# First stage: value bias by a 128-row product, low parts by adding loads, inverse table and one high part placed earlier

## The edit

The kernel no longer replaces channel 0 by ones. The bias of `v` comes from one more product per chunk, with 128 rows of which rows 0 and 32 are used; the bias of `u` is added by the activation from a small column tile `bu_sb`. `uv_lo` and `wr_lo` are made by a negated copy on POOL and a DMA that adds the source to it. `conv_out` of three of the four entries goes from DVE to ACT, the order of the first stage changes on PE, ACT and DVE, two of the five steps of each reciprocal root are merged, `lagw` is loaded in two pieces, `uv` comes ahead of the second tile of `x`, and `w1` is issued once both low parts are in. The load of `inv_hl` is issued, in two pieces, before POOL waits for the spectrum. `y_high(1, 1)` stands ahead of `w1_high(4)` and `w1_high(5)`.

```diff
@@ sync: order of the loads
-            sp.dma_start(lagw_sb[:], lagw).then_inc(lagw_in, 16)
+            sp.dma_start(lagw_sb[:, 0:2 * P], lagw[:, 0:2 * P]).then_inc(lagw0_in, 16)
             sp.dma_start(xt[0][:], x[:, 0:NB, :]).then_inc(x_in[0], 16)
-            sp.wait_ge(zeroed, 3)
-            sp.dma_start(row_sb[0:1], rows).then_inc(rows_in, 16)
+            sp.dma_start(uv_sb[16:P], uv[16:P]).then_inc(uv_in, 16)
+            sp.dma_start(uv_sb[1:16], uv[1:16]).then_inc(uv_in, 16)
+            sp.dma_start(uv_sb[0:1], uv_first[1:2]).then_inc(uv_in, 16)
+            sp.dma_start(lagw_sb[:, 2 * P:M_END], lagw[:, 2 * P:M_END]).then_inc(lagw_in, 16)
             for t in range(1, T):
                 sp.dma_start(xt[t][:], x[:, NB * t:NB * t + NB, :]).then_inc(x_in[t], 16)
-            sp.dma_start(uv_sb[:], uv).then_inc(uv_in, 16)
-            sp.dma_start(uv_first_sb[:], uv_first).then_inc(uv_first_in, 16)
+            sp.dma_start(lag_table[:], lag_dft).then_inc(lag_dft_in, 16)
+            sp.dma_start(bu_sb[:], uv[0:1, 0:CH].rearrange("o (c p) -> p (o c)", p=P),
+                         allow_slow_non_contiguous=True).then_inc(bu_in, 16)
+
+            sp.wait_ge(uv_lo_done, 16)
+            sp.wait_ge(wr_lo_done, 16)
             for h in range(4):
                 sp.dma_start(w1_raw[:, 2 * h:2 * h + 2], w1[:, 2 * h:2 * h + 2]).then_inc(w1_in[h], 16)
-                if h == 0:
-                    sp.dma_start(lag_table[:], lag_dft).then_inc(lag_dft_in, 16)
@@ gpsimd
-            pool.dma_start(fwd_hl[:], fwd_parts).then_inc(fwd_hl_in, 16)
-            pool.wait_ge(uv_in, 16)
-            pool.wait_ge(uv_first_in, 16)
-            pool.tensor_tensor(uv_sb[:], uv_sb[:], uv_first_sb[:], ALU.subtract).then_inc(uv_less, 1)
...
-            pool.wait_ge(net_hw, 5)
-            pool.tensor_copy(wr_hi, lagw_sb[:, M_R:M_R + CH]).then_inc(wr_done, 1)
-            pool.wait_ge(wr_done, 1)
-            pool.tensor_tensor(wr_lo, lagw_sb[:, M_R:M_R + CH], wr_hi.bitcast(F32), ALU.subtract).then_inc(wr_done, 1)
-            pool.wait_ge(uv_hi_done, 1)
-            pool.tensor_tensor(uv_lo[:], uv_sb[:], uv_hi[:].bitcast(F32), ALU.subtract).then_inc(uv_lo_done, 1)
+            pool.wait_ge(vb_in, 32)
+            pool.tensor_copy(vb_pad[0:1], vb_sb[0:1]).then_inc(vb_split, 1)
+            pool.tensor_scalar(vb_pad[LOW_ROW:LOW_ROW + 1], vb_sb[LOW_ROW:LOW_ROW + 1], -1.0, None, ALU.mult
+                               ).then_inc(vb_split, 1)
+            pool.wait_ge(vb_split, 2)
+            pool.dma_start(vb_pad[LOW_ROW:LOW_ROW + 1], vb_sb[LOW_ROW:LOW_ROW + 1], accum_op=ALU.add
+                           ).then_inc(vb_done, 16)
+            pool.wait_ge(uv_in, 48)
+            pool.tensor_scalar(uv_lo[:], uv_sb[:], -1.0, None, ALU.mult).then_inc(uv_neg_done, 1)
+            pool.wait_ge(uv_neg_done, 1)
+            pool.dma_start(uv_lo[:], uv_sb[:], accum_op=ALU.add).then_inc(uv_lo_done, 16)
+            pool.tensor_copy(uv_hi[:], uv_sb[:]).then_inc(uv_hi_done, 1)
+            pool.wait_ge(x_in[1], 16)
+            pool.dma_start(fwd_hl[:], fwd_parts).then_inc(fwd_hl_in, 16)
+            pool.wait_ge(lagw_in, 16)
+            pool.tensor_scalar(wr_lo, lagw_sb[:, M_R:M_R + CH], -1.0, None, ALU.mult).then_inc(wr_neg_done, 1)
+            pool.wait_ge(wr_neg_done, 1)
+            pool.tensor_copy(wr_hi, lagw_sb[:, M_R:M_R + CH]).then_inc(wr_hi_done, 1)
+            pool.dma_start(wr_lo, lagw_sb[:, M_R:M_R + CH], accum_op=ALU.add).then_inc(wr_lo_done, 16)
...
+            pool.wait_ge(g_mm, 2)
+            for rows_of in (slice(0, EVEN_ROWS), slice(EVEN_ROWS, HALF)):
+                pool.dma_start(inv_hl[rows_of], inv_parts[rows_of]).then_inc(inv_in, 16)
             pool.wait_ge(rows_in, 16)
             pool.wait_ge(spec_done, 1)
             pool.tensor_tensor(spec[0:1, 0], spec[0:1, 0], row_sb[0:1, R_BR:R_BR + CH], ALU.add).then_inc(spec_bias, 1)
-            pool.wait_ge(g_mm, 2)
-            pool.dma_start(inv_hl[:], inv_parts).then_inc(inv_in, 16)
@@ tensor
             def v_chunk(k):
...
+                pe.matmul(o, two_ones[:], vb_pad[:], start=True, stop=False)
+                pe.matmul(o, th, uv_hi[:, CH:2 * CH], start=False, stop=False)
                 pe.matmul(o, th, uv_lo[:, CH:2 * CH], start=False, stop=False)
                 pe.matmul(o, tl, uv_hi[:, CH:2 * CH], start=False, stop=True).then_inc(v_mm, 1)
@@ tensor: order
-            net_bias(1, 0)
+            keep_busy(2)
             centred(0)
-            net_bias(1, 1)
+            for h in range(2):
+                net_bias(1, h)
+            variance(0)
             for h in range(2):
                 net_mean(2, h)
-            net_last(0)
-            variance(0)
-            net_last(1)
+            for h in range(2):
+                net_last(h)
+            keep_busy(2)
+            spread_rstd(0)
+            keep_busy(2)
             for h in range(2):
                 net_last_bias(h)
             centred(1)
-            keep_busy(3)
             net_last_scale()
-            keep_busy(6)
-            spread_rstd(0)
-            keep_busy(3, 4, ident)
             variance(1)
+            v_chunk(0)
+            v_chunk(1)
             lag_spectrum(0)
             lag_spectrum(1)
-            for k in range(GROUPS):
-                v_chunk(k)
+            v_chunk(2)
+            v_chunk(3)
             spread_rstd(1)
             spectrum(0)
@@ scalar
+            def conv_out(t, b):
+                g = NB * t + b
+                act.wait_ge(conv_done, g + 1)
+                act.activation(ht[t][:, b, 0], sc[t][:, b, K - 1:K - 1 + HALF], ACT.Identity, scale=coef[:, 2, g:g + 1]
+                               ).then_inc(h_done[t], 1)
+                act.activation(ht[t][:, b, 1, ::-1], sc[t][:, b, K - 1 + HALF:L], ACT.Identity,
+                               scale=coef[:, 2, g:g + 1]).then_inc(h_done[t], 1)
...
             y_high(1, 0)
+            y_high(1, 1)
             w1_high(4)
             w1_high(5)
-            y_high(1, 1)
             eo_high(3)
@@ vector
             def norm_rstd(t):
-                rs1(dve.tensor_scalar(rs1_v[:], bank[6 + t][0:HALF, 0:GROUPS], LN_EPS, None, ALU.add))
                 rs1(dve.reciprocal(rs1_y[:], rs1_r[t][:]))
                 rs1(dve.tensor_tensor(rs1_t[:], rs1_y[:], rs1_y[:], ALU.mult))
-                rs1(dve.scalar_tensor_tensor(rs1_t[:], rs1_t[:], -0.5, rs1_v[:], ALU.mult, ALU.mult))
-                rs1(dve.scalar_tensor_tensor(rs1_y[:], rs1_t[:], 1.5, rs1_y[:], ALU.add, ALU.mult))
+                rs1(dve.scalar_tensor_tensor(rs1_t[:], variance_of(t), LN_EPS, rs1_t[:], ALU.add, ALU.mult))
+                rs1(dve.scalar_tensor_tensor(rs1_y[:], rs1_t[:], -3.0, rs1_y[:], ALU.add, ALU.mult))
...
-            for h in range(2):
-                conv_out(0, h)
+            conv_out(0, 1)
+            for h in range(2):
                 net_scale_row(1, h)
             conv_start(1)
-            for b in range(NB):
-                conv_rest(1, b)
-            for h in range(2):
-                net_scale_row(2, h)
-            for b in range(NB):
-                conv_out(1, b)
+            conv_rest(1, 0)
             norm_rstd(0)
             norm_spread(0)
+            conv_rest(1, 1)
+            for h in range(2):
+                net_scale_row(2, h)
+            norm_xn(0)
+            norm_lo(0)
```

More of the change, by code:

```diff
@@ L33 @@
 LAGS = 2 * LO
+EVEN_ROWS = 16 * (HALF // 16)
 LQ = LAGS // HALF
@@ L44 @@
 C_END = C_BG + NE
+LOW_ROW = 32
 R_BL, R_BR, R_END = 0, 3 * P, 3 * P + CH
@@ L70, in build @@
         ones = sb("ones", [HALF, P])
-        spread = [sb(f"spread{t}", [HALF + 1, GROUPS, HALF]) for t in range(T)]
+        spread = [sb(f"spread{t}", [HALF, GROUPS, HALF]) for t in range(T)]
         iota_e = sb("iota_e", [P, GROUPS, NE])
@@ L112, in build @@
         xc1 = [fb(f"xc1{t}", [P, TOK]) for t in range(T)]
-        rs1_v, rs1_y, rs1_t = (fb(n, [HALF, GROUPS]) for n in ("rs1_v", "rs1_y", "rs1_t"))
+        rs1_y, rs1_t = (fb(n, [HALF, GROUPS]) for n in ("rs1_y", "rs1_t"))
         rs1_r = [fb(f"rs1_r{t}", [HALF, GROUPS]) for t in range(T)]
@@ L121, in build @@
         g_lo = fb("g_lo", [P, LAGS], F32R)
-        wr_hi, wr_lo = (fb(n, [P, LAGS], F32R)[:, 0:CH] for n in ("wr_hi", "wr_lo"))
+        fb("net_rest", [P, 2 * LAGS])
         n_scale = [fb(f"n_scale{l}", [P, LAGS]) for l in range(2)]
@@ L169, in build @@
         hl1 = [mb(f"hl1{t}", [P, 2, TOK], F32R) for t in range(T)]
+        wr_hi, wr_lo = (mb(n, [P, CH], F32R)[:] for n in ("wr_hi", "wr_lo"))
+        two_ones = mb("two_ones", [P, HALF], F32R)
+        vb_pad = mb("vb_pad", [P, CH], F32R)
+        bu_sb = mb("bu_sb", [P, MC])
         pr.append(mb("pr3", [HALF, 2, CH]))
@@ L203, in build @@
         z_done, tau_done, coef_steps = sem("z_done"), sem("tau_done"), sem("coef_steps")
-        uv_less, uv_hi_done, uv_lo_done, gate_done = (
-            sem(n) for n in ("uv_less", "uv_hi_done", "uv_lo_done", "gate_done"))
```

(97 more changed lines are left out.)

83 lines of the change are left out of this document (37 added, 46 removed).

## The program it belongs to

```python
def reference(x, ...):                       # x (32, 375, 128), all float32
    h = tok(x)            # per channel, 128-tap decaying average, 248 tokens left
    h = h + attn(layernorm(h), ...)
    h = h + ffn(layernorm(h), ...)

def tok(x, W, b):
    tau = sigmoid((x[:, -1] @ W.T + b) / 10 - 3)
    powers = tau[:, None] ** arange(128)[None, :, None]
    return depthwise_conv(x, powers[:, ::-1] / powers.sum(1, keepdims=True))

def attn(x, Wu, bu, Wv, bv, Wo, bo, Wp, bp, Wl, bl, Wr, br):
    u, v = silu(x @ Wu.T + bu), silu(x @ Wv.T + bv)       # 384 wide each
    a = idx * Wp + bp                                     # idx: the lags
    for i in range(3):
        a = relu(srms(a)) @ Wl[i].T + bl[i]
    a = relu(srms(a)) @ Wr.T + br
    out = irfft(rfft(v, 2 * n) * rfft(a, 2 * n))[:n]      # a long convolution over tokens
    return (u * out) @ Wo.T + bo

def ffn(x, Wg, bg, W1, b1, W2, b2):          # 8 experts, hidden 512, the best two
    gates = softmax(x @ Wg + bg)
    combine = renormalised top-2 of gates
    hidden = relu(x @ W1[e] + b1[e])         # computed for every expert
    return sum_e combine[e] * (hidden @ W2[e] + b2[e])
```

## The kernel as it stood

| what | before |
|---|---|
| median of 3 runs | 169.58 us (169.0 to 170.15) |
| the profiled execution | 169.37 us, span 167.6 us on its slowest core |
| spans of the 8 cores | 166.4 to 167.6 us |
| granted TensorE clock, mean of a core | 0.995 to 1.000 |
| busy share PE, DVE, ACT, POOL | 96%, 78%, 75%, 42% |
| chain that ended last | PE 88%, DMA 3%, DVE 3%, ACT 2%, issue 1%, POOL 1% |
| DMA, mean over the span | 97 GB/s, 16.31 MB |

### One profiled run, no edit

One profiled execution on the slowest core, in us unless ns is written; L12 is line 12 of the kernel. 1 busy time (PEld: TensorE's weight loads), 2 busy tenths in 40 slices (PEclk: granted clock), 3 DMA queues, 4 the chain that ended last, 5 costly groups with the idle time before them and its releaser, 6 DMA issues.

```text
span 167.6 us, 2583 instructions; the slowest of 8 cores (166.4 to 167.6 us)
## 1 busy us (share of the span) xinstructions
PE 161.0 (96%) x818; PEld 132.7 (79%) x818; DVE 130.9 (78%) x270; ACT 125.6 (75%) x227; POOL 69.9 (42%) x70
## 2 busy tenths in 40 slices
PE   7899999999997999999999999999999999999991
PEld 7355788888997688988886878788888888888890
DVE  7989998898998996474793855999877676686763
ACT  3545539999998646687883878697888888899960
POOL 7405720461729495600288084543034322434142
PEclk9999999999999999999999999999999999999999
DMA  4999940069734659953840000000005830000001
GB/s 76 268 275 263 229 133 32 0 144 282 190 45 80 114 163 200 182 102 45 277 167 0 0 0 2 0 0 0 4 4 88 301 158 4 2 0 0 0 0 61
DMA packets 4847, 16.31 MB, mean 97 GB/s; under 512 B 621, under 2 KB 1261, under 8 KB 4578
## 3 DMA queue, kind: packets, MB, share of 16 engines
q1 hardware_dynamic: 3682, 11.54, 24.2%
q0 software_dynamic: 1152, 4.62, 14.4%
HBM read 15.62 MB, written 0.54 MB: 96 GB/s over the span
## 4 chain that ended last, share of the span: by engine, by line
PE 88%; DMA 3%; DVE 3%; ACT 2%; issue 1%; POOL 1%; DVEq 0%; SPq 0%; POOLq 0%
PE ps L749 9%; PE ps L753 9%; PE ps L750 9%; PE ps L772 9%; PE ps L771 9%; PE ps L793 8%; DMA lagw_sb<-lagw 3%; PE ps L616 3%; PE ps L630 3%; PE ps L617 3%; PE ps L618 3%; PE ps L443 3%; PE ps L445 3%; PE ps L444 3%; PE ps L450 2%; PE ps L473 2%
## 5 line engine op out<-in xcount | busy, mean ns | idle before, releaser
L1421 DVE TENSOR_TENSOR hid_lo<-hid,hid_hi 128x496 fp32r<-128x496 f32 x64 | 48.7, 762 | 23.7 <-ACT hid_hi L1024 23.4
L1018 ACT ACTIVATE hid<-ps,start_sb 128x496 f32<-128x496 f32 x64 | 43.2, 675 | 15.4 <-PE ps L753 13.2
L431 POOL TENSOR_TENSOR h<-h,scaled 128x496 f32<-128x496 f32 x15 | 25.3, 1684 | 58.9 <-DVE scaled L1387 58.9
L1024 ACT ACTIVATE hid_hi<-hid 128x496 fp32r<-128x496 f32 x64 | 39.1, 611 | 0.5
L749 PE MATMUL ps<-hl,w_hi 128*128 128x496 f32 x64 | 26.3, 410 | 0.0
L771 PE MATMUL ps<-hid_hi,w_hi 128*128 128x496 f32 (+1 forms) x68 | 25.5, 376 | 0.0
L772 PE MATMUL ps<-hid_hi,w_lo 128*128 128x496 f32 (+1 forms) x68 | 25.5, 375 | 0.0
L753 PE MATMUL ps<-hl,w_hi 128*128 128x496 f32 x64 | 24.9, 389 | 0.0
L750 PE MATMUL ps<-hl,w_lo 128*128 128x496 f32 x64 | 24.8, 387 | 0.0
L793 PE MATMUL ps<-hid_lo,w_hi 128*128 128x496 f32 x60 | 23.2, 387 | 0.0
L616 PE MATMUL ps<-inv_hl,y_hi 124*128 124x248 f32 x48 | 14.4, 299 | 0.9 <-POOL y_lo L398 0.9
(11 more groups left out here) (207 smaller groups left out, 324.1 us busy)
## 6 DMA issues: line engine op xcount, KB each, us to landing
cb<-comb_dram SPq DMA_DIRECT2D x8, 496.0 KB, 8.0
w_lo<-w POOLq DMA_DIRECT2D x6, 512.0 KB, 7.5
w_raw<-w SPq DMA_DIRECT2D x4, 512.0 KB, 18.7
w_raw<-w SPq DMA_DIRECT2D x2, 1024.0 KB, 8.9
inv_hl<-inv_parts POOLq DMA_DIRECT2D x1, 961.0 KB, 8.3
xt<-x_t SPq DMA_DIRECT2D x2, 375.0 KB, 6.2
lag_table<-lag_dft SPq DMA_DIRECT2D x1, 480.5 KB
fwd_hl<-fwd_parts POOLq DMA_DIRECT2D x1, 480.5 KB, 11.8
```

The lines of the kernel that those rows point to most:

```text
L431: pool.tensor_tensor(h2[t][:], h2[t][:], scaled[e % 2][:], ALU.add).then_inc(added, 1)
L1018: act.activation(hid[j % NH][:], bank[k % 2][:, 0:TOK], ACT.Relu, bias=col(C_B1 + k)).then_inc(hid_r, 1)
L1024: act.activation(hid_hi[j % NR][:], hid[j % NH][:], ACT.Copy).then_inc(hid_h, 1)
L1421: dve.tensor_tensor(hid_lo[k % NR][:], hid[j % NH][:], hid_hi[k % NR][:].bitcast(F32), ALU.subtract).then_inc(hid_l, 1)
```

## Timing with the edit

New time over old: 0.990, so faster.

The kernel after takes 167.74 us (167.61 to 167.85, 4 runs) beside 169.29 us (168.96 to 170.15) for the kernel before on the same chip: ratio 0.990, 95% interval 0.9859 to 0.9941. Two later groups, each on one chip with its own runs of the kernel before, gave 0.9935 (0.9905 to 0.9964) and 0.9897 (0.9854 to 0.994). So the change gains about 1%: 1.55, 0.85 and 1.94 us in the three groups; 3.0 us were forecast.

The account below looks back on a forecast made before the run. Up to about 25 us DVE, stretched by POOL, was taken as the limit, then TensorE. Terms -3.5 + 0.7 + 0.5 - 0.7 gave about -3.0 us: 166.4 us, 8 times in 10 between 164.0 and 168.8.

Parts of the forecast that it names:

- The spectra start 3.5 us earlier: First stage: DVE reaching the folds some 2.5 us earlier and two v chunks of about 1.05 us start the spectra about 3.5 us earlier.
- 2.5 us that DVE would come earlier to the folds: First stage, DVE: passes taken off POOL or moved early and three conv_outs off DVE bring the folds some 2.5 us earlier.
- two v chunks moved into filler time: TensorE, first stage: two v chunks, about 1.05 us, go ahead of the lag spectrum into filler time.
- Four bias products take back 0.7 us: TensorE, v chunks: bias products cost 0.175 us each; the four later ones take back 0.7 us.
- POOL's new passes take back half a microsecond: First stage: POOL's new passes may take back half a microsecond of DVE, counted as +0.5 us.
- The earlier high part removes 0.7 us: High part of batch 1 ahead of two weight splits removes most of TensorE's 0.74 us idle time at 47 to 52 us.
- The way to the other side: Low parts late on POOL's queue; w1, v chunks and first weight split wait: near 171.5 us; slower by over 1%: 0.07.

## Looking back

### Why the prediction was right on the side and forecast twice the gain

**The measured time of 167.74 us lies in the stated range of 164.0 to 168.8 us, and "faster" came true, by about 1.0% in two groups of runs and 0.65% in a third; but the forecast gain was 3.0 us and the measured one 1.55, 0.85 and 1.94 us.** The main cause of the gain is that TensorE lost two pieces of idle or filler time: the products with the spectrum start 1.97 us earlier (at 28.27 instead of 30.24 us), and a wait of 0.9 us for a low part at about 52 us is gone. The cause of the missing part is that the first stage was sized from DVE's busy time alone, while DVE then waited for ACT and TensorE had work of its own in the way, and that a swapped pair of DVE operations, which the prediction passed over, costs 0.9 us. Term by term, on the slowest core of each trace:

- **"The spectra start 3.5 us earlier": they start 1.97 us earlier. This is the step that failed.** It was the sum of 2.5 us that DVE would come earlier to the folds, the last operation the lag spectrum waits for, and of 1.05 us for two v chunks moved into filler time. That POOL had stretched DVE is true: two scale rows went from 2.27 to 0.70 us and the spread from 2.24 to 0.67 us. But the folds came only 1.4 us earlier (23.14 instead of 24.55 us); in the trace DVE waits 2.06 us for results of ACT on the way, where it had waited 0.2 us. No run shortened these waits, so that they are the whole difference is read from the trace and not tested. And TensorE came to the lag spectrum only 0.8 us earlier (24.35 instead of 25.15 us), since the two chunks now stood ahead of it: the folds were ready 0.3 us before TensorE was. The rest of the 1.97 us is that the way from the lag spectrum to the first spectrum product became 1.17 us shorter. The two parts also drew on one account: 2.5 us and the chunks' 1.4 us (with their bias products) were both to come out of fillers, of which the chain before held 2.87 us. The 1.34 us of fillers that are left were never taken out; from the two times above that could bring the lag spectrum some 0.3 us earlier (an estimate), until it meets the folds.
- **The two chunks themselves were sized about right.** With the lag spectrum put ahead of them again, and fillers to hold the clock, the median core took 166.0 instead of 164.7 us, 1.3 us.
- **"Four bias products take back 0.7 us": 0.66 us.** The v products between the spectrum and u take 2.79 instead of 2.13 us.
- **"POOL's new passes take back half a microsecond": at most 0.2 us on five cores, 0.45 us on three.** With copying loads in place of the passes over uv and the net weights, the way from the first centring to the lag spectrum was 11.48 us; with the passes it was 11.41 and 11.67 us on two cores, and 12.1 us on the three cores where a pass over one row took 3.7 to 3.9 us instead of 1.2 to 1.3 us. These three began early and ended at 164.5 to 165.0 us, as the others did. On the slowest core the term is nothing. Where a long row pass met slow first products, in a later run of the same kernel, the next pass met DVE's scan (2.13 instead of 0.73 us), TensorE waited 1.0 us, and the core ended at 167.1 beside 164.6 us. On that chip six of twelve runs had such a core, and the gain there was 0.85 us although the median core gained 1.8; whether moving the row passes cures it was not settled.
- **"The earlier high part removes 0.7 us": 1.2 us** in the trace (the output product of tile 0 is 2.53 us earlier, the first u product 1.33 us). With this one line put back the kernel took 168.9 us, ratio 0.9987, TensorE waited 1.0 us again, and the way from the lag spectrum to the experts took 1.3 us longer on all eight cores. Mechanism right, size low.
- **What was missing: the swapped sum.** The sum of batch 3 runs before the norm of tile 0 and beside POOL's subtraction, 2.59 instead of 0.95 us. From the experts' first product to the end it takes 99.4 to 99.7 us on the eight cores before and 100.3 to 100.6 us after. With the pair put back, beside the same kernel without that on one chip, the time was 166.64 instead of 167.6 us and the median core 163.8 instead of 164.7 us.

Between these points of the two traces the differences are -1.97, +0.64, -1.20 and +0.73, in all -1.8 us, the difference of the spans (167.6 to 165.8 us). They meet the spans by construction; that the median cores of all runs differ as much (166.6 to 164.8 us) is a check, and the runs with one line put back test the last two. The missing 1.5 us of the first stage and the 0.7 us of the swap make 2.2 us; that only 1.2 us of the 3.0 were missing in the trace is luck, since the high part gained 0.5 us more than its term and POOL's passes cost 0.5 us less.

The way to the other side, low parts that arrive late, did not happen: the adding load of uv_lo took 4.9 us and TensorE never waited for it. How it would look was seen when copying loads stood in for POOL's passes: uv_hi landed 13.08 us after its issue on one core, TensorE waited 2.1 us and then ran at the lower clock, and that core took 168.8 us.

The long sum has a simple shape in the trace: POOL's subtraction starts at 61.01 and ends at 63.18 us, the sum issued at 61.42 ends at 64.01, 0.83 us after POOL. The Trainium skill, SBUF — State Buffer, "SBUF: two separate sides", says that the port pair shared by the two engines is an "exclusive lock, not a bandwidth split", which a DVE operation with two inputs in SBUF contends for with a GpSimd operation that reads SBUF, and that whichever starts first has it to its end. The trace agrees: of the 2.59 us, 1.76 passed before POOL ended and 0.83 after.

### What to carry to other kernels

When an engine is freed, ask next what it will wait for and what the others still have to do: here two DVE passes became 3.1 us shorter, DVE's last operation of the stage came 1.4 us earlier, since it now waited 2.1 us for ACT, and TensorE 0.8 us earlier. Fillers counted once cannot be spent twice. Read every swapped line of a diff against what runs on the other engine at that moment; a DVE sum beside a POOL subtraction cost 0.9 us, the same sum one operation later nothing. And with eight cores look at the median core as well as the slowest: 1.8 us of gain on the one was 0.85 to 1.94 us on the other.

### What the runs showed of the hardware

- A short pause can lower TensorE's clock for longer than itself. With the lag spectrum put ahead of the two v chunks TensorE idled 0.8 to 1.3 us before it on all eight cores. On five the granted clock was 0.50 to 0.58 from 24 to 26 us, and on the slowest the lag spectrum took 3.17 instead of 1.68 us; on three, after 0.88 or 0.89 us of idle time, it stayed at 1.00. What decides between the two is open. With fillers in the pause it stayed at 1.00 on all, and the median core was 1.6 us faster (1.2 us with the chips' difference taken out). The Trainium skill, TensorE: Matmul & The Clock Gate, "What's actually happening", says that the default state is the throttled one, 1.2 GHz, and that activity releases it; the trace agrees, the v products after the pause taking 0.32 us where they take 0.18 us at 1.00, and the clock being back at 1.00 from 28 us on.
- Cores differ in their first products although the granted clock reads 1.00 on all (5 to 12 us, kernel after). In the profile after, the bias products of the net's first layer take 1.86 us on core 0 and 1.00 us on core 1, and core 0 ends 1.0 us later:
```profile
8.17 1.86 PE L501 MATMUL ps<-n_scale,row_sb 128*128 128x248 f32 x4
```
```profile
7.09 1.00 PE L501 MATMUL ps<-n_scale,row_sb 128*128 128x248 f32 x4
```
- On POOL a negation of one row of 384 elements took 1.2 to 1.3 us on most cores and 3.7 to 3.9 us on some (three of eight in each of two profiles of the same kernel).
